# Nine products of ones, 33 more identity products and another order of steps in a six-layer decoder

**Trace summary.** How to read it: one execution, slowest core, us unless ns; L and a number is a source line. 1 busy time by engine, 2 the same in 40 slices (tenths; PEclk the granted TensorE clock), 3 DMA queues, 4 the chain that set the end, 5 groups by cost and what they waited for, 6 DMA issues and landing times.

```text
span 251.9 us, 8100 instructions; the slowest of 8 cores (246.9 to 251.9 us)
## 1 busy us (share of the span) xinstructions
PE 210.7 (84%) x3196; PEld 188.0 (75%) x3196; DVE 135.3 (54%) x382; ACT 75.7 (30%) x195; POOL 31.9 (13%) x42
## 2 busy tenths in 40 slices
PE   0999996996558996979999689989989979876991
PEld 0888986995558884869999587768968967765980
DVE  3485234833372118552346646678654477775482
ACT  2001421311211001157456324332220153445460
POOL 0000100000455001000000200443220200010000
PEclk9999999999999998699999979999999999999897
DMA  6999999920000004400029500000000000000000
GB/s 148 260 337 315 283 218 236 271 76 3 5 3 5 3 5 141 196 4 0 3 81 312 236 3 0 0 4 5 5 3 0 3 1 0 3 3 0 3 10 12
DMA packets 5125, 20.10 MB, mean 80 GB/s; under 512 B 480, under 2 KB 1376, under 8 KB 4576
## 3 DMA queue, kind: packets, MB, share of 16 engines
q1 hardware_dynamic: 4944, 19.45, 26.1%
q10 hardware_dynamic: 144, 0.13, 0.2%
HBM read 19.45 MB, written 0.13 MB: 78 GB/s over the span
## 4 chain that ended last, share of the span: by engine, by line
PE 65%; DVE 14%; issue 11%; POOL 3%; ACT 3%; DMA 2%; DVEq 1%; POOLq 0%; ACTq 0%
PE front L358 12%; PE front L349 6%; PE front L490 6%; PE front L948 5%; PE back L948 3%; PE back L1337 3%; DVE res L920 2%; PE front L438 2%; DVE q_sb L1478 2%; DMA x_inT<-in_xT 2%; DVE nmax L805 2%; PE back L731 1%; PE front L713 1%; PE back L713 1%; PE front L731 1%
## 5 line engine op out<-in xcount | busy, mean ns | idle before, releaser
L358 PE MATMUL front<-x_inT,wqkv_sb 128*64 128x128 f32 x512 | 30.4, 274 | 2.0 <-issue 2.0
L358 PEld LDWEIGHTS front<-x_inT,wqkv_sb 128*64 128x64 f32 x512 | 28.6, 137 | 3.9 <-issue 3.4
L1337 PE MATMUL back<-xT,v_sb 128*128 128x128 f32 x120 | 18.8, 293 | 4.1 <-DVE q_sb L1478 3.1
L349 PE MATMUL front<-x_inT,wqkv_sb 128*128 128x256 f32 x64 | 16.2, 421 | 5.7 <-DMA x_inT<-in_xT 5.7
L539 POOL TENSOR_TENSOR mv<-mv,mhalf 128x1 f32<-128x1 f32 x12 | 6.6, 548 | 111.9 <-DVE mv L535 111.9
L1337 PEld LDWEIGHTS back<-xT,v_sb 128*128 128x128 f32 x120 | 16.0, 201 | 6.0 <-issue 5.7
L374 ACT ACTIVATE v_sb<-front 128x1024 f32<-128x1024 f32 x8 | 8.4, 1051 | 40.0 <-PE front L358 40.0
L403 DVE SCALAR_TENSOR_TENSOR q_sb<-front,ksum 128x1024 f32<-128x1024 f32 x8 | 9.8, 1224 | 18.7 <-PE front L358 18.7
L349 PEld LDWEIGHTS front<-x_inT,wqkv_sb 128*128 128x128 f32 x64 | 13.6, 215 | 7.9 <-issue 5.7
L490 PE MATMUL front<-wqkv_sb,o_sb 64*64 64x128 f32 x512 | 16.0, 272 | 0.4 <-issue 0.4
L490 PEld LDWEIGHTS front<-wqkv_sb,o_sb 64*64 64x64 f32 x512 | 14.2, 133 | 1.4 <-issue 1.1
(11 more groups left out here) (373 smaller groups left out, 419.7 us busy)
## 6 DMA issues: line engine op xcount, KB each, us to landing
wqkv_sb<-in_w_qkv SPq DMA_DIRECT2D x4, 1024.0 KB, 21.5
wqkv_sb<-in_w_o SPq DMA_DIRECT2D x8, 512.0 KB, 19.0
v_sb<-in_g_w SPq DMA_DIRECT2D x1, 3840.0 KB, 14.5
wqkv_sb<-in_w_qkv SPq DMA_DIRECT2D x8, 256.0 KB, 6.6
wqkv_sb<-in_f_w SPq DMA_DIRECT2D x1, 2048.0 KB, 9.8
small_sb<-in_small SPq DMA_DIRECT2D x1, 1519.0 KB, 20.1
small_sb<-in_small SPq DMA_DIRECT2D x1, 836.0 KB, 12.6
x_inT<-in_xT ACTq DMA_DIRECT2D x1, 128.0 KB, 4.4
```

Of the source, the lines that this page charges most:

```text
L349: mm = nc.tensor.matmul(fb[m % 4][:, k * S:(k + 1) * S], wqkv_sb[:, 0, (2 * m + k) * P:(2 * m + k + 1) * P], x_inT[:, :], start=True, stop ...
L358: mm = nc.tensor.matmul(double[half * HALF:(half + 1) * HALF, i // 4, (i % 4) * P:(i % 4 + 1) * P], wqkv_sb[:, w, (8 * m + i) * HA:(8 * m ...
L1337: mm = nc.tensor.matmul(hidden_bank(t, e, w)[:, tile(kf)], g_sb[:, w, a:a + P], xT[:, tile(t)], start=True, stop=True)
```

**Timings so far.**

| | before |
|---|---|
| time, median of 2 runs | 252.66 us (252.33 to 252.98) |
| profiled execution, time | 253.43 us |
| its span on the slowest core (core 1) | 251.9 us |
| TensorE busy, share of the span | 210.7 us, 84% |
| TensorE weight loads | 188.0 us, 75% |
| VectorE, ScalarE, GpSimd busy | 135.3, 75.7, 31.9 us |
| mean granted TensorE clock, dies 0 and 1 | 0.970, 0.973 |
| share of TensorE in the chain that ended last | 65% |
| identity products into `back` (L948) | 96 records, 12.5 us |
| first wait of TensorE, for x_inT | 5.7 us |

**Computes.**

```python
x = ln(x + linear_attention_over_64_heads(x))          # q, k = relu; sum over heads of k v; times Wo
x = ln(x + softmax_cross_attention_16_heads(x, ctx))
x = ln(x + top2_of_8_experts_relu(x))
x = ln(x + gated_delta_rule(x))                        # conv, silu, 4 heads, gate, and a second branch
x = ln(x + prefix_sum_attention(ctx, ctx, x))          # elu + 1, cumsum
x = ln(x + top2_of_8_experts_silu(x) + shared(x))
```

**Modification.** START_KEEP: TensorE first multiplies a tile of ones with itself nine times, into a bank of `back`; the ones are written by VectorE as its first instruction, into `att`, and TensorE waits for that. N: 5 steps of three identity products in the last part of the first attention (strand W1) and the first steps of C0. M: 6 steps of them between the end of C and the start of S. A, B, K and L keep their number of steps. ORDER is new from the first line to the last. The other blocks only name the new strands.

```diff
@@ -109,6 +109,7 @@
 KEEP = 3
+START_KEEP = 9
...
-    "A": ["keep"] * 4, "B": ["keep"] * 4, "K": ["keep"] * 12, "L": ["keep"] * 12,
+    "A": ["keep"] * 4, "B": ["keep"] * 4, "K": ["keep"] * 12, "L": ["keep"] * 12, "M": ["keep"] * 6, "N": ["keep"] * 5,
...
 ORDER = """
-    F:18 X:1 F:3 X:2 F:2 X:2 F:2 X:1 F:3 X:1 F:5 G0:5 G1:2 W0:1 G1:2 W0:2 G1:1 W0:5 W1:1 W0:1 W1:3 C0:1 W1:2 W0:1
-    C0:1 W1:1 C0:1 W1:3 C0:1 C1:2 C0:1 C1:1 C0:1 C1:1 C0:1 C1:1 C0:1 C1:1 C0:1 A:2 C0:1 C1:1 C0:1 A:1 C1:1 C0:1 A:1
-    C0:2 C1:1 B:1 C0:1 C1:1 C0:1 B:1 C0:1 C1:1 C0:2 C1:1 B:2 C1:1 C0:1 C1:1 C0:1 C1:1 C0:1 C1:1 C0:1 C1:2 C0:1 C1:1
-    C0:1 C1:3 C0:1 C1:1 C0:1 C1:4 K:1 D:1 K:3 D:1 Z:1 K:4 S0:2 K:1 S0:1 K:3 S0:2 S1:2 S0:2 Z:1 S1:1 S0:3 S1:1 S0:1
-    S1:1 Z:2 S1:1 S0:2 S1:1 S0:2 Z:1 S1:1 S0:1 S1:1 S0:1 Z:1 S1:1 S0:1 S1:1 S0:1 Z:1 T0:1 S1:1 T0:1 S0:1 S1:2 T0:2
-    S1:1 T0:1 S1:1 T0:1 L:2 S1:1 L:1 T0:1 S1:1 T0:1 L:1 T0:1 L:1 T0:1 L:2 T0:2 S1:2 L:3 T1:2 T0:1 T1:1 L:1 T0:1 L:1
-    T0:1 T1:1 T0:2 T1:2 T0:1 T1:1 T0:1 T1:3 T0:2 T1:2 T0:1 T1:1 T0:1 T1:2 T0:1 T1:1 T0:1 T1:1 T0:1 T1:4 T0:1 T1:1
-    T0:2 T1:7
+    F:18 X:1 F:1 X:1 F:3 X:2 F:1 X:1 F:3 X:1 F:1 X:1 F:6 G0:5 G1:2 W0:1 G1:1 W0:2 G1:2 W0:5 W1:2 W0:1 W1:4 W0:1 W1:1
+    C0:1 W1:1 C0:1 N:1 W1:1 C0:1 N:3 W1:1 N:1 C0:1 C1:2 C0:1 C1:1 C0:2 C1:1 C0:2 C1:1 A:2 C0:1 C1:1 A:2 C0:1 C1:1
+    C0:1 C1:1 C0:2 C1:1 C0:2 B:1 C1:1 B:1 C0:1 C1:1 C0:1 C1:2 B:1 C0:1 B:1 C1:1 C0:1 C1:2 C0:1 C1:1 C0:2 C1:4 C0:1
+    C1:1 C0:1 C1:3 M:2 C0:1 C1:1 C0:1 M:1 C1:1 Z:1 K:1 D:1 M:1 K:4 D:1 M:1 K:2 S0:1 K:2 S0:1 K:1 S0:1 K:1 M:1 Z:1
+    K:1 S0:1 S1:2 S0:1 S1:1 S0:4 S1:1 S0:1 S1:1 S0:1 S1:1 S0:1 Z:1 S0:2 S1:1 S0:1 S1:1 S0:1 S1:1 S0:1 Z:1 S1:1 S0:1
+    S1:1 Z:1 T0:1 S0:1 Z:1 S1:1 T0:1 S0:1 Z:1 S1:2 T0:2 S1:1 T0:2 L:2 S1:1 L:1 T0:2 L:2 S1:1 T0:2 L:1 S1:1 L:1 T0:1
+    L:1 T0:1 S1:2 T1:1 T0:1 L:1 T1:1 L:2 T1:1 T0:1 L:1 T0:2 T1:1 T0:1 T1:1 T0:1 T1:1 T0:1 T1:1 T0:1 T1:3 T0:1 T1:2
+    T0:1 T1:1 T0:1 T1:2 T0:1 T1:1 T0:1 T1:2 T0:1 T1:1 T0:1 T1:5 T0:2 T1:5
 """
...
@@ tensor
+                warm = att[:, 0].rearrange("p h d -> p (h d)")
+                pe.wait_ge(sem["dve_chain"], 1)
+                for _ in range(START_KEEP):
+                    nc.tensor.matmul(bb[0][:, 0:P], warm, warm, start=True, stop=True)
...
+                     "M": k_pe(pe, "M", fb[0][:, 0:P]), "N": k_pe(pe, "N", fb[3][:, 2 * P:3 * P]),
...
@@ vector
                 chain = chained(dve, "dve_chain")
+                chain(nc.vector.memset(att[:, 0], 1.0))
```

More of the change, by code:

```diff
@@ L1589, in _ @@
             def _(pe):
-                run({"F": f_pe(pe), "G0": g_pe(pe, 0), "G1": g_pe(pe, 1), "W0": w_pe(pe, 0), "W1": w_pe(pe, 1), "X": x_pe(pe), "C0": c_pe(pe, 0), "C1": c_pe(pe, 1), "A": k_pe(pe, "A", bb[3][:, P:2 * P]), "B": k_pe(pe, "B", fb[3][:, P:2 * P]), "K": k_pe(pe, "K", fb[0][:, 0:P]), "L": k_pe(pe, "L", bb[1][:, 0:P]), "D": d_pe(pe), "Z": k_none(pe, "Z"), "S0": s_pe(pe, 0), "S1": s_pe(pe, 1),
+                warm = att[:, 0].rearrange("p h d -> p (h d)")
+                pe.wait_ge(sem["dve_chain"], 1)
+                for _ in range(START_KEEP):
+                    nc.tensor.matmul(bb[0][:, 0:P], warm, warm, start=True, stop=True)
+                run({"F": f_pe(pe), "G0": g_pe(pe, 0), "G1": g_pe(pe, 1), "W0": w_pe(pe, 0), "W1": w_pe(pe, 1), "X": x_pe(pe), "C0": c_pe(pe, 0), "C1": c_pe(pe, 1), "A": k_pe(pe, "A", bb[3][:, P:2 * P]), "B": k_pe(pe, "B", fb[3][:, P:2 * P]), "M": k_pe(pe, "M", fb[0][:, 0:P]), "N": k_pe(pe, "N", fb[3][:, 2 * P:3 * P]), "K": k_pe(pe, "K", fb[0][:, 0:P]), "L": k_pe(pe, "L", bb[1][:, 0:P]), "D": d_pe(pe), "Z": k_none(pe, "Z"), "S0": s_pe(pe, 0), "S1": s_pe(pe, 1),
                      "T0": t_pe(pe, 0), "T1": t_pe(pe, 1)})
@@ L1596, in _ @@
                 nc.scalar.preload_act_table_set("exp_and_others")
-                run({"F": f_act(act), "G0": g_act(act, 0), "G1": g_act(act, 1), "W0": w_act(act, 0), "W1": w_act(act, 1), "X": x_act(act), "C0": c_act(act, 0), "C1": c_act(act, 1), "A": k_none(act, "A"), "B": k_none(act, "B"), "K": k_none(act, "K"), "L": k_none(act, "L"), "D": d_act(act), "Z": z_act(act), "S0": s_act(act, 0), "S1": s_act(act, 1),
+                run({"F": f_act(act), "G0": g_act(act, 0), "G1": g_act(act, 1), "W0": w_act(act, 0), "W1": w_act(act, 1), "X": x_act(act), "C0": c_act(act, 0), "C1": c_act(act, 1), "A": k_none(act, "A"), "B": k_none(act, "B"), "M": k_none(act, "M"), "N": k_none(act, "N"), "K": k_none(act, "K"), "L": k_none(act, "L"), "D": d_act(act), "Z": z_act(act), "S0": s_act(act, 0), "S1": s_act(act, 1),
                      "T0": t_act(act, 0), "T1": t_act(act, 1)})
@@ L1611, in _ @@
                 run({"F": f_dve(dve, chain), "G0": g_dve(dve, chain, 0), "G1": g_dve(dve, chain, 1), "W0": w_dve(dve, chain, 0), "W1": w_dve(dve, chain, 1), "X": x_dve(dve, chain), "C0": c_dve(dve, chain, 0), "C1": c_dve(dve, chain, 1),
-                     "A": k_none(dve, "A"), "B": k_none(dve, "B"), "K": k_none(dve, "K"), "L": k_none(dve, "L"), "D": d_dve(dve, chain), "Z": z_dve(dve, chain), "S0": s_dve(dve, chain, 0), "S1": s_dve(dve, chain, 1), "T0": t_dve(dve, chain, 0), "T1": t_dve(dve, chain, 1)})
+                     "A": k_none(dve, "A"), "B": k_none(dve, "B"), "M": k_none(dve, "M"), "N": k_none(dve, "N"), "K": k_none(dve, "K"), "L": k_none(dve, "L"), "D": d_dve(dve, chain), "Z": z_dve(dve, chain), "S0": s_dve(dve, chain, 0), "S1": s_dve(dve, chain, 1), "T0": t_dve(dve, chain, 0), "T1": t_dve(dve, chain, 1)})
             @block.gpsimd
             def _(gps):
-                run({"F": f_pool(gps), "G0": g_pool(gps, 0), "G1": g_pool(gps, 1), "W0": w_pool(gps, 0), "W1": w_pool(gps, 1), "X": x_pool(gps), "C0": c_pool(gps, 0), "C1": c_pool(gps, 1), "A": k_none(gps, "A"), "B": k_none(gps, "B"), "K": k_none(gps, "K"), "L": k_none(gps, "L"), "D": d_pool(gps), "Z": z_pool(gps), "S0": s_pool(gps, 0), "S1": s_pool(gps, 1),
+                run({"F": f_pool(gps), "G0": g_pool(gps, 0), "G1": g_pool(gps, 1), "W0": w_pool(gps, 0), "W1": w_pool(gps, 1), "X": x_pool(gps), "C0": c_pool(gps, 0), "C1": c_pool(gps, 1), "A": k_none(gps, "A"), "B": k_none(gps, "B"), "M": k_none(gps, "M"), "N": k_none(gps, "N"), "K": k_none(gps, "K"), "L": k_none(gps, "L"), "D": d_pool(gps), "Z": z_pool(gps), "S0": s_pool(gps, 0), "S1": s_pool(gps, 1),
                      "T0": t_pool(gps, 0), "T1": t_pool(gps, 1)})
```

**Effect.** The edit cost 2.2% of the run time.

The change made the kernel slower: 1.022 times the time of before (95% interval 1.016 to 1.028), which is 256.5 to 259.0 us against 252.5 us (median of 10); whether the loss is over 2% the interval leaves open. The median of all 11 timed executions was 273.45 us, because in 8 of the 12 listed ones, the profiled one counted, some pairs of cores had a mean granted clock of 0.85 to 0.88 instead of 0.96 to 0.99; the ratio leaves those out.

What follows compares the result with a forecast made beforehand. Where the change adds work, cross-engine chains of TensorE filling banks and VectorE or ScalarE draining them were taken as the bound. 252.7 - 2.4 - 0.7 + 1.2 + 0.7 gave 251.5, with some order gain 250.9 us; range 247.0 to 254.5.

Steps and rivals of the forecast that it cites:

- The new order moves work by tenths of a microsecond, either way: Whole step list: the new order was to shift work by tenths of a microsecond, as gain or loss.
- The dip around 100 us costs some 2.4 us, and filling the wait removes it: Cross attention's query product and scores at clock 0.50: 0.89 + 0.94 us, plus about 0.6 us on small products beside them.
- N and M stand 1 to 2 us and 0.7 us in front of ready work: Identity products before the cross attention and around the delta rule's projections: the part not hidden in waits delays ready work.
- both dips: Clock falls to 0.50 around 100 us and again around 147 us, priced at 2.4 us and about 0.7 us.
- the sum: The forecast's total: 252.7 - 2.4 - 0.7 + 1.2 + 0.7 gives 251.5 us, before some gain of the order.
- The nine products at the start give nothing, for the clock was already at 1.00: Kernel start: nine products run before x_inT lands, with the clock read as already 1.00, so no gain.
- The strongest way to the other side: Clock falls anyway and identity products, at double cost, precede cross attention and projections: 256 us; slower by over 2% had 0.07.
- the two old places: Stretches around 100 us and 147 us, after TensorE waits of 1.22 and 3.22 us, where the clock fell to 0.50.

**Why the prediction was wrong.**

The forecast was 250.9 us (247.0 to 254.5) with 0.07 for slower by over 2%; measured were 1.022 times the time of before, 256.5 to 259.0 us. **The main cause is the new order of the steps in cross attention, first experts and delta rule.** With these three stretches put back in the old order, and all added products kept, the median core took 247.6 us; with them in the new order it took 252.4 and 254.4 us in two profiled executions on two chips, and before the change 248.3 us. (These are cores at full clock or with short dips. On cores granted 0.81 of full clock for the first 170 us, the kernel with the three stretches in the old order had a median span of 264.6 us and the changed kernel 273.8 us, on one chip.)

- **"The new order moves work by tenths of a microsecond, either way": this is the step that failed.** It was an assumption; no row stood behind it. The three stretches lost 3.0, 1.0 and 3.0 us, of which 1.7, 1.0 and 1.9 us on cores whose clock never fell. On each engine a step in the list waits for its inputs and everything behind it waits too. In the cross attention the second tile's shift product went behind the first tile's values and a step that waits for ScalarE, from 106.15 to 109.22 us, and the turned scores that need it started 2.6 us later. In the delta rule GpSimd had a scaling that is read only later in front of the product that TensorE waited for, and that wait grew from 1.17 to 2.27 us. That these two placements are what the stretches lost is read from the timelines; neither was put back alone. For the 1.0 us of the experts no cause was looked for.
- **The new wait can cost twice.** Right behind those 2.27 us the slowest core's clock fell to 0.50 for 6.8 us; a group of level products took 1.12 us there and 0.68 us on a core at full clock. In a second profiled execution of the changed kernel, on another chip, four of eight cores had such a dip at 189 to 191 us. In the two profiles with the delta rule in the old order and the rest new no core had one there (one core had one at 202 us). The prediction looked for dips only at two places of the slowest core of before, though the cores of before had them elsewhere too, four at 203 to 206 us and two at 230 to 232 us.
- **"The dip around 100 us costs some 2.4 us, and filling the wait removes it": the second half held, the first did not.** On a core where the dip was gone the query product took 1.13 instead of 2.05 us and the scores 1.15 instead of 2.09 us. N took it away on cores 1, 3 and 6 of eight in the first profile; on the other five the clock fell for 3.4 us at 101.5 to 104.4 us. But the time did not follow. The rows came from core 1, where the dip lasted 6.8 us; on six of eight cores of before it lasted 3.4 us. In the old order the cross attention took 30.3 us on the cores with the long dip (before, and with the start products alone), 29.2 to 29.7 us on those with the short one, and 29.6 us with N and no dip at all.
- **"N and M stand 1 to 2 us and 0.7 us in front of ready work": about right, but nothing stood against it.** 24 records of N in 2.94 us stood ahead of tile 0's second scores, which could have started some 1.2 us earlier. Added to the old order with the start products, on cores at 0.81, N and M took both dips away on all eight cores and the time still rose by 2.0 us (267.48 against 265.44 us), where the sum has a fall of 1.2 us (2.4 and 0.7 gained, 1.2 and 0.7 lost). At full clock the kernels with and without them had medians of 247.6 and 248.0 us, so that they pay for themselves at best. The two kernels differ in the order of start and tail too, so this last figure is not theirs alone.
- **"The nine products at the start give nothing, for the clock was already at 1.00": wrong.** The column shows 1.00 where the trace has no entry yet. The projections of before came 0.43 us apart, twice the later 0.21 us, up to 8.7 to 11.7 us. The products brought the last k projection from 21.4 to 19.5 us. Of that, with the start products as the only change, 0.9 us were left at the end of the first attention (95.0 for 95.9 us) and 0.3 to 0.8 us in the median span.
- **The strongest way to the other side** was put at 256 us, near the measured time, but for another reason, so that its nearness is luck: that the clock falls all the same at the two old places and the identity products cost double there. It fell there on five and on three of eight cores; the three cores at full clock almost to the end took 250.6, 251.2 and 251.6 us nonetheless, above the 248.3 us of the median core before.

What stays open: which single steps of the cross attention, the experts and the delta rule carry the 7 us. Two others, tile 1's second scores and its k k^T product, were put back where the old order had them and brought nothing to the end (275.0 us at 0.81, before 264.8 us).

**What to carry to other kernels.**

A list of steps that every engine follows in order is a change of its own, and the largest one here: ask for each moved step what stands behind it on its engine and whether that is ready, and test filler work and a new order apart. Price a dip of the clock by what the stretch takes on cores that have it and cores that don't, not by the products inside it: here the filled waits took the dips away and gained nothing. A gain in mean clock (0.97 to 0.99) says nothing on the time when the chain is held elsewhere. Where the profile's clock reads 1.00 at the very start, count the records per microsecond before believing it.

**What the runs showed of the hardware.**

- TensorE was granted a third level, 0.81 of full speed, from about 10 us to 170 to 175 us, on whole chips or on single pairs of cores (0 and 1 in one run, 2 and 3 in another) while the other cores ran at full clock; it made the start-products kernel's cores 261.3 us against 246.5 to 249.6 us. The Trainium skill (TensorE: Matmul & The Clock Gate, "Seeing it yourself") states a peak-current limiter that takes a whole die to 13/16 once three of its cores run dense matmuls. The level agrees; here two cores of a die had it and its other two did not, and it ended some 90 us before the kernel did, with TensorE still busy.
- How many cores had that level differed: on the three chips of the experiments, by a mean clock under 0.9, 108 of 240 cores in the 30 executions of before, and 342 of 416 in the 52 executions of the kernels that all have the start products (with the start products alone 110 of 128). What brings it on is not shown.
- At 0.81 the start products bought next to nothing: the last k projection began at 21.3 us with them, where it began at 19.7 us on cores at full clock.
